# Attention in a two-layer block: values as 64-column weights with the turned probabilities moving, and the division by the sum ahead of the turn

**Trace summary.** The page is one execution under the profiler, slowest core; times in us unless marked ns, Lnnn a source line. Parts: engine busy times, 40 slices in busy tenths (PEclk is TensorE's granted clock), DMA queues, the critical chain, the costliest instruction groups (busy, mean ns, idle before and its releaser), DMA issues. The chain is left out here.

```text
span 2213.6 us, 36119 instructions
## 1 busy us (share of the span) xinstructions
PE 2048.8 (93%) x13672; PEld 1781.1 (80%) x13672; DVE 1492.5 (67%) x2231; ACT 1041.9 (47%) x1731; POOL 473.6 (21%) x429
## 2 busy tenths in 40 slices
PE   5999999999999999999999999488888989989998
PEld 4678888888888988888888888376766878878787
DVE  5658867868868868778778785477755545545453
ACT  2446555555646556556456453111115535445353
POOL 3002212212212222222122123100003313223231
PEclk9889999999999999999999999789988999999999
DMA  3000000000000000000000001300010000000000
GB/s 106 20 15 1 15 20 15 1 21 16 1 21 15 1 21 15 1 20 16 1 20 15 1 6 51 127 1 1 0 34 1 1 11 1 1 11 1 10 1 11
DMA packets 23189, 35.86 MB, mean 16 GB/s; under 512 B 4448, under 2 KB 19968, under 8 KB 22784
## 3 DMA queue, kind: packets, MB, share of 16 engines
q1 hardware_dynamic: 23040, 33.62, 4.6%
HBM read 31.52 MB, written 2.10 MB: 15 GB/s over the span
## 5 line engine op out<-in xcount | busy, mean ns | idle before, releaser
L833 DVE SCALAR_TENSOR_TENSOR conv<-piece,w,conv 128x1022 f32<-128x1022 f32 (+2 forms) x480 | 613.7, 1279 | 65.7 <-ACT conv L748 51.0
L76 PE MATMUL piece<-xnT_hi,w_hi 128*128 128x512 f32 x768 | 325.0, 423 | 0.5 <-DVE w_lo L843 0.5
L78 PE MATMUL piece<-xnT_hi,w_lo 128*128 128x512 f32 x768 | 308.7, 402 | 0.0
L77 PE MATMUL piece<-xnT_lo,w_hi 128*128 128x512 f32 x768 | 306.7, 399 | 0.0
L748 ACT ACTIVATE conv<-piece,w 128x1024 f32<-128x1024 f32 x160 | 177.5, 1109 | 216.5 <-PE piece L78 215.7
L1745 DVE TENSOR_REDUCE at_nm<-at_S 128x1 f32<-128x128 f32 (+3 forms) x256 | 124.8, 489 | 192.9 <-PE at_S L1566 190.4
L971 POOL TENSOR_TENSOR rs<-rs,minus_half 128x8 f32<-128x8 f32 x64 | 104.7, 1636 | 695.0 <-DVE rs L908 695.0
L1692 ACT ACTIVATE at_P<-at_S,at_nm 128x128 f32<-128x128 f32 (+3 forms) x256 | 134.7, 526 | 201.1 <-DVE at_nm L1745 200.0
L759 ACT ACTIVATE conv<-conv 128x1024 f32<-128x1024 f32 x160 | 168.7, 1054 | 30.6 <-DVE conv L833 27.3
L1590 PE MATMUL at_O<-at_vin,at_PT 128*128 128x64 f32 x1280 | 172.6, 266 | 5.3 <-DVE at_o L1756 5.3
L78 PEld LDWEIGHTS piece<-xnT_hi,w_lo 128*128 128x128 f32 x768 | 147.3, 192 | 35.8
(11 more groups left out here) (257 smaller groups left out, 4283.1 us busy)
## 6 DMA issues: line engine op xcount, KB each, us to landing
w<-in_w_pack SPq DMA_DIRECT2D x16, 778.0 KB, 4.2
conv<-in_x SPq DMA_DIRECT2D x8, 512.0 KB, 5.4
conv<-in_d_w SPq DMA_DIRECT2D x2, 1024.0 KB
wo<-in_w_out SPq DMA_DIRECT2D x8, 256.0 KB, 2.7
mi_ew<-in_expert_w SPq DMA_DIRECT2D x1, 2048.0 KB
conv<-in_woT SPq DMA_DIRECT2D x1, 2048.0 KB, 16.3
out<-acc SPq DMA_DIRECT2D x4, 512.0 KB, 3.1
conv<-in_wq_up SPq DMA_DIRECT2D x1, 1024.0 KB, 12.0
```

The source lines that it names most:

```text
L76: pe.matmul(out, w[0], x[0], start=first, stop=False)
L77: pe.matmul(out, w[0], x[1], start=False, stop=False)
L78: return pe.matmul(out, w[1], x[0], start=False, stop=last)
L833: dve.scalar_tensor_tensor(dst, piece[slot][:, :, 0:T - k], tap_w(u, ch, TAPS - 1 - k), dst, ALU.mult, ALU.add)\
```

**Starting point.**

| | before |
|---|---|
| time, median of 3 runs | 2218.57 us (2211.92 to 2223.34) |
| span of the profiled execution | 2213.6 us |
| PE busy over the span | 2048.8 us (93%) |
| PEld busy | 1781.1 us (80%) |
| DVE busy | 1492.5 us (67%) |
| ACT busy | 1041.9 us (47%) |
| POOL busy | 473.6 us (21%) |
| granted clock of TensorE, mean | 0.961 |
| in 1850 to 1864 us, of 14.00 us: PE, PEld, DVE, ACT, POOL | 13.81, 12.22, 7.72, 8.32, 5.14 us |

**Reference program.**

```python
q_c = _rmsnorm(x @ wq_down.T, q_norm_w)
kv_c = _rmsnorm(x @ wkv_down.T, kv_norm_w)      # KV_RANK = 64
kv_up = (kv_c @ wkv_up.T).reshape(bs, seq_len, H, NOPE + VDIM)
k_nope, v = (kv_up[..., :NOPE], kv_up[..., NOPE:])
...
scores = jnp.einsum('bqhd,bkhd->bhqk', q, k) * scale
scores = jnp.where(causal[None, None], scores, -jnp.inf)
probs = jax.nn.softmax(scores.astype(jnp.float32), axis=-1).astype(q.dtype)
out = jnp.einsum('bhqk,bkhv->bqhv', probs, v).reshape(bs, seq_len, H * VDIM)
return out @ wo.T
```

**Change tried.** The causal part of a head's probabilities now has a buffer of its own (10 blocks of 128x128, two heads' worth), and so has the turned one, in the space of x that attention does not use. At step n VectorE divides head (n-4)/4 when the step begins a head: a reciprocal of its four sums and one multiplication for each of its four blocks of rows. TensorE then turns by key block j instead of query block i (unit n-5, lag 6 for the copies), so that a turned key block holds all its queries side by side. `vin` of key block j is the weight, 64 columns, and the turned P moves, 512 to 128 columns; the two heads of a pair write the lower and the upper half of at_O's partitions, and the four key blocks accumulate there at steps 12, 13, 14 and 14 of the pair. ScalarE copies at_O to oT directly. The buffer `o`, its division and its turn are gone.

```diff
-            divide = {8 * pr + 7 + CH: pr for pr in range(APAIRS)}
-            turn_out = {min(8 * pr + 10 + CH, UNITS + CH): pr for pr in range(APAIRS)}
-            for n in range(UNITS + CH + 1):
-                yield n, unit(n), unit(n - 2), unit(n - 3), unit(n - 4), divide.get(n), turn_out.get(n)
+            def head(n):
+                return n // CH if 0 <= n < UNITS and n % CH == 0 else None
+
+            applied = {}
+            for pr in range(APAIRS):
+                for j, late in enumerate((12, 13, 14, 14)):
+                    applied.setdefault(8 * pr + late, []).append((pr, j))
+            kept = {8 * pr + 15: pr for pr in range(APAIRS)}
+            for n in range(UNITS + CH + 4):
+                yield n, unit(n), head(n - 4), unit(n - 5), unit(n - 6), applied.get(n, ()), kept.get(n)
...
             def turn(b, n):
-                pe.wait_ge(s.at_exp, b * UNITS + n + 1)
+
+                h, j = n // CH, n % CH
+                if j == 0:
+                    pe.wait_ge(s.at_P, b * AH + h + 1)
                 if n >= 2:
-                    evacuated(b, n - 2)
-                for j in range(n % CH + 1):
-                    mm = pe.transpose(psT[n % 2][:, j * 128:(j + 1) * 128], PR[n % 3][:, j * 128:(j + 1) * 128], m.ident[:, :])
+                    evacuated(b, (n - 2) // CH, (n - 2) % CH)
+                for i in range(j, CH):
+                    mm = pe.transpose(psT[n % 2][:, (i - j) * 128:(i - j + 1) * 128], scored_block(PR[h % 2], i, j, 1), m.ident[:, :])
                 mm.then_inc(s.at_turned, 1)
 
-            def values(b, n):
-                evacuated(b, n)
-                if n % 8 == 0 and n:
-                    pe.wait_ge(s.at_o, b * APAIRS + n // 8)
-                i = n % CH
-                at = n % 8 * KVR
-                for j in range(i + 1):
-                    mm = pe.matmul(psO[:, at:at + KVR], PT[n % 3][:, j * 128:(j + 1) * 128], vin[:, j, :],
-                                   start=(j == 0), stop=(j == i))
+            def values(b, pr, j):
+
+                for hh in range(2):
+                    evacuated(b, 2 * pr + hh, j)
+                if j == 0 and pr:
+                    pe.wait_ge(s.at_oT, b * APAIRS + pr)
+                for hh in range(2):
+                    mm = pe.matmul(psO[hh * KVR:(hh + 1) * KVR, j * 128:T], vin[:, j, :], turned_block(PT[hh], j),
+                                   start=(j == 0), stop=(j == CH - 1))
                 mm.then_inc(s.at_pv, 1)
-
-            def turn_out(b, pr):
-                pe.wait_ge(s.at_o, b * APAIRS + pr + 1)
-                pe.wait_ge(s.at_sin, b * APAIRS + min(pr + 3, APAIRS))
-                for i in range(CH):
-                    mm = pe.transpose(psQ[1][:, i * 128:(i + 1) * 128], o[:, i, :, :].rearrange("p h r -> p (h r)"), m.ident[:, :])
-                mm.then_inc(s.at_oT_ready, 1)
...
+            def divide(b, h):
+
+                of_head = [x[:, h // 2 % 2, h % 2, :] for x in (sm, rc)]
+                dve.wait_ge(s.at_exp, b * UNITS + (h + 1) * CH)
+                dve.reciprocal(of_head[1], of_head[0]).then_inc(s.at_rc, 1)
+                dve.wait_ge(s.at_rc, b * AH + h + 1)
+                for i in range(CH):
+                    p = scored_block(PR[h % 2], i)
+                    mm = dve.tensor_scalar(p, p, of_head[1][:, i:i + 1], None, ALU.mult)
+                mm.then_inc(s.at_P, 1)
+
+            def step(b, n, made, divided, _, left, __, ___):
+                if left is not None and left % CH == 0:
+                    h = left // CH
                     dve.wait_ge(s.at_turned, b * UNITS + left + 1)
-                    dve.tensor_copy(PT[left % 3][:, :], psT[left % 2][:, :]).then_inc(s.at_evD, 1)
+                    if h >= 2:
+                        dve.wait_ge(s.at_pv, (b * APAIRS + h // 2 - 1) * CH + 1)
+                    dve.tensor_copy(turned_block(PT[h % 2], 0), psT[left % 2][:, :]).then_inc(s.at_evD, 1)
                 if made is not None:
                     w = (n % CH + 1) * 128
                     dve.wait_ge(s.at_s_ready, b * UNITS + n + 1)
...
                 if divided is not None:
-                    par = divided % 2
-                    dve.wait_ge(s.at_exp, b * UNITS + divided * 8 + 8)
-                    dve.reciprocal(rc[:, par, :, :], sm[:, par, :, :]).then_inc(s.at_rc, 1)
-                    dve.wait_ge(s.at_rc, b * APAIRS + divided + 1)
-                    dve.wait_ge(s.at_pv, b * UNITS + divided * 8 + 8)
-                    if divided:
-                        dve.wait_ge(s.at_oT_ready, b * APAIRS + divided)
-                    dve.tensor_tensor(o[:, :, :, :].rearrange("p i h r -> p h i r"),
-                                      psO[:, :].rearrange("p (h i r) -> p h i r", h=2, i=CH),
-                                      rc[:, par, :, :, None].to_broadcast([128, 2, CH, KVR]), ALU.mult).then_inc(s.at_o, 1)
+                    divide(b, divided)
```

More of the change, by code:

```diff
@@ L1471, in attention @@
     UNITS = AH * CH
+    CAUSAL = 128 * CH * (CH + 1) // 2
     with ExitStack() as ctx:
@@ L1492, in attention @@
         qT = [split(f"at_qT{i}", [128, T]) for i in range(2)]
-        PR = [sb(f"at_P{i}", [128, T]) for i in range(3)]
-        PT = [sb(f"at_PT{i}", [128, T]) for i in range(3)]
+        PR = [sb(f"at_P{i}", [128, CAUSAL]) for i in range(2)]
+        spare = m.x[:, CH:, :].rearrange("p t d -> p (t d)")
+        PT = [spare[:, i * CAUSAL:(i + 1) * CAUSAL] for i in range(2)]
         nm, sm, rc = (sb(f"at_{n}", [128, 2, 2, CH]) for n in ("nm", "sm", "rc"))
-        o = sb("at_o", [128, CH, 2, KVR])
         psS = [ctx.enter_context(nc.psum_tensor(f"at_S{i}", [128, 512], F32)) for i in range(3)]
@@ L1502, in attention @@
                  "at_g1", "at_q_ready", "at_cos", "at_sin", "at_qsum", "at_q_hi", "at_qT", "at_s_ready",
-                 "at_nm", "at_exp", "at_turned", "at_evA", "at_evD", "at_pv", "at_rc", "at_o",
-                 "at_oT_ready", "at_oT", "at_out_ready", "at_sg", "at_fin", "at_stored")
+                 "at_nm", "at_exp", "at_rc", "at_P", "at_turned", "at_evA", "at_evD", "at_pv",
+                 "at_oT", "at_out_ready", "at_sg", "at_fin", "at_stored")
         block = ctx.enter_context(nc.Block())
@@ L1513, in unit, with scored_block, turned_block @@
                 return n if 0 <= n < UNITS else None
-            divide = {8 * pr + 7 + CH: pr for pr in range(APAIRS)}
-            turn_out = {min(8 * pr + 10 + CH, UNITS + CH): pr for pr in range(APAIRS)}
-            for n in range(UNITS + CH + 1):
-                yield n, unit(n), unit(n - 2), unit(n - 3), unit(n - 4), divide.get(n), turn_out.get(n)
+            def head(n):
[7 more added lines that the diff above has]
+                yield n, unit(n), head(n - 4), unit(n - 5), unit(n - 6), applied.get(n, ()), kept.get(n)
         STEPS = list(steps())
         AHEAD = 2
+        def scored_block(t, i, j=0, tiles=None):
+            at = 128 * (i * (i + 1) // 2 + j)
+            return t[:, at:at + 128 * (i + 1 - j if tiles is None else tiles)]
+        def turned_block(t, j):
+            at = 128 * (j * CH - j * (j - 1) // 2)
+            return t[:, at:at + 128 * (CH - j)]
         def of_pair(t, n):
@@ L1551, in queries @@
                     wait(pe, s.at_sin, b * APAIRS + pr)
-                    if pr >= 3:
-                        pe.wait_ge(s.at_oT, b * APAIRS + pr - 2)
                     mm = split_matmul(pe, psQ[1][:, :], [w[:, pr, :] for w in wqs2], [x[:, :] for x in qin])
@@ L1567, in scores, with evacuated @@
                     .then_inc(s.at_s_ready, 1)
-            def evacuated(b, n):
-                if n % CH == CH - 1:
-                    pe.wait_ge(s.at_evD, b * AH + n // CH + 1)
+            def evacuated(b, h, j):
+                if j == 0:
+                    pe.wait_ge(s.at_evD, b * AH + h + 1)
                 else:
-                    pe.wait_ge(s.at_evA, b * AH * (CH - 1) + n // CH * (CH - 1) + n % CH + 1)
+                    pe.wait_ge(s.at_evA, (b * AH + h) * (CH - 1) + j)
             def turn(b, n):
-                pe.wait_ge(s.at_exp, b * UNITS + n + 1)
+                h, j = n // CH, n % CH
+                if j == 0:
+                    pe.wait_ge(s.at_P, b * AH + h + 1)
@@ L1618, in first_queries, with step @@
                 queries(b, 1)
-            def step(b, n, made, turned, _, applied, __, turned_out):
+            def step(b, n, made, _, turned, __, applied, ___):
                 if n % CH == CH - 1 and n // CH + 2 < AH:
@@ L1626, in step @@
                     turn(b, turned)
[L1627 to L1630, removed]
+                for pr, j in applied:
+                    values(b, pr, j)
             def output(half):
@@ L1682, in _, with step @@
             act.activation(wqs2[0][:, :, :], wqs[:, :, :], ACT.Copy).then_inc(s.at_w_hi, 1)
-            def step(b, n, made, _, left, __, ___, turned_out):
-                if left is not None and left % CH < CH - 1:
-                    w = (left % CH + 1) * 128
```

(27 more changed lines are left out.)

**Effect.** New time over old: 1.0844, so slower.

The changed kernel took 2406.82 us (median of 4 runs, 2398.81 to 2410.15) against 2218.52 us before: 1.0844 times as long, 95% interval 1.081 to 1.0878, or 188 us more. The prediction of 2268 us had the side right and the size wrong.

What follows compares the result with a forecast made beforehand. TensorE was taken to bound attention: 4.1 us of standstill a pair against 2.7 us given back is 1.4 us, 45 us over 32 pairs, plus some 5 us of drain, giving 2268 us, 8 in 10 between 2230 and 2310.

Steps and rivals of the forecast that it cites:

- a loop: Attention, each head: scores, maximum, rope, division, then the turn; division lands 2.8 to 3.5 us after scores, TensorE's work fills 0.6 to 1.5.
- the size of the loop's cost: TensorE's standstill before the turn in attention: about 2.0 us a head, 4.1 us a pair.
- shorter products and the missing turn of the output: TensorE in attention: values fall from 4.2 to 2.4 us a pair, and the output's turn saves 0.44 us more.
- the price of the division: VectorE, each head: 1.3 us for scaling four blocks of P, 0.3 us for the reciprocal and its semaphore.
- the clock of TensorE: TensorE in attention: value passes priced at full clock, at most 0.12 us each; no term for a lower clock.
- the 50 us predicted: Net loss in attention: 1.4 us a pair, 45 us over 32 pairs, and some 5 us for the longer drain.
- what the change gives back: TensorE in attention: 2.7 us a pair, about 88 us over 32 pairs if all were on the path.
- waiting for the division of the output: TensorE in attention: some 0.5 us of waiting, counted per pair of heads as saved.
- the stretch that the prediction read: One pair of heads in attention, 1850.83 to 1864.74, lasting 13.9 us; TensorE was said to hardly rest there.
- The overlap of the two heads itself: Value passes onto alternating column halves: twelve took 2.83 us at half clock, so at most 0.12 us each at full clock.
- the strongest case for a faster kernel: Attention: VectorE's division overlaps TensorE's work, stalls shrink under 1 us a head, about 2185 us; chance of faster 0.14.

**Why the side was right and the size wrong.**

**Main cause: the division stands on TensorE's path.** The prediction said that dividing P ahead of the turn makes a loop (the first scores of the next head, their maximum, the rope, which is the pair of products with cosines and sines, then the division, and only then the turn of the head before) in which TensorE stands still. That holds. In the changed kernel the turn waited 166.3 us for the divided P, 2.6 us a head. With the same divisions written to a buffer that nobody reads, so that TensorE waits for the exponentials alone, the kernel took 2251.75 us in place of 2406.82 us: 155 of the 188 us lost come from where the division stands, with all that the waits bring with them; the causes below are parts of it or of the gain set against it, and do not add to it.

**The step that failed: the size of the loop's cost.** The prediction let TensorE stand still for about 2.0 us a head, 131 us in all, and took every other duration at full clock. The runs showed 166 us of waiting, and beside it a lower clock, put at nothing in the sum, that cost some 96 us more. TensorE's time in attention adds up so: it was busy 545.9 us in place of 506.3, and stood still for 183.6 us in place of 31.3. With the division left out it was busy 449.7 us at a clock of 0.98. So the shorter products and the missing turn of the output took off 57 us, and the same matmuls at the lower clock put 96 us on: an estimate from these busy times. Together, 166 us of waits, less 14 us of other standing still, plus 96 us, less 57 us, make 191 us; the profiled spans differ by 192 us.

**Missed: the price of the division.** The prediction took 1.3 us a head for the four multiplications, from a like operation measured while GpSimd was idle. In the changed kernel they took 2.3 us (1115 + 342 + 408 + 475 ns), or 2.1 us from the start of the first to the end of the last. The rope's product, just ahead of the division, releases GpSimd's addition, and VectorE's first block did not end before that addition had. With the addition held back until after the division the first block took 286 ns, all four 1.27 us from start to end, which is the price that the prediction had, and the kernel 2308.3 us. Of these 98 us, 53 us are the shorter wait; the granted clock rose too, from 0.84 to 0.90 in 1900 to 2200 us, and TensorE's busy time fell by 48 us.

The Trainium skill, page SBUF — State Buffer, section "Who interferes with whom", states that a VectorE instruction in a two-port mode and a GpSimd instruction exclude each other for the whole of an instruction, and that tensor_scalar can enter such a mode. The trace agrees: in the changed kernel 1151 to 1307 ns beside the addition (56 heads), 285 to 289 ns without one (8 heads).

**Missed: the clock of TensorE.** After a wait of 2.8 us the granted clock was 0.50 for the next 3 us, four transposes took 1.11 us where they take 0.66 us at full clock, and in 1900 to 2200 us the mean was 0.84 against 0.98 before. The proof that this costs by itself: with 20 useless transposes in each wait the clock stayed at 0.99 and the kernel took 2346.99 us, 60 us less, although in 60 of 64 heads the transposes lasted longer than the wait. Without its 1280 transposes (141 us) TensorE was busy 453 us in attention there, in place of 545.9 us. With the later addition and 12 transposes together it took 2285.49 us. So the two missed costs are worth at least 121 of the 188 us. What is left, 70 us over the kernel before, holds some time of the transposes too; that it comes near the 50 us predicted is in part luck, as the gain in the sum was too large.

**Missed: what the change gives back.** The prediction counted 2.7 us a pair of heads, 88 us, if all lay on the path. With no division at all the kernel took 2188.02 us, 23 us less than the kernel before beside it (15 to 29 us by its interval). Of the 88 us, 72 were shorter products and the missing turn of the output; TensorE's busy time fell by 57 us. The values of a pair take 2.6 us, not 2.4, and behind each of their three groups the next scores or query matmul takes 0.20 us longer than its like (0.32 us against 0.12 us), where in the kernel before it took at most 0.06 us longer. The other 16 us were 0.5 us a pair of waiting for the division of the output. They were not there to be won: in the stretch that the prediction read TensorE was busy for 13.81 of 14.00 us, and its waits for that division were 8.7 us in the whole kernel. And without the division 38 us went into a new wait, the turn for ScalarE's copy of the turned block two units back. In the changed kernel itself that wait does not show; there TensorE stands still for P. The overlap of the two heads itself came as predicted: the 4 passes of 512 columns took 1.01 us.

The Trainium skill, page TensorEngine Tiling (Array Packing), section "Key Properties", says that a change of tiling mode drains TensorE. That fits the 0.20 us behind each group of 64-column weights; no run here separates a drain from another cause of it.

**The other side.** The stalls did not shrink to under 1 us a head, as the strongest case for a faster kernel wanted; they were 2.6 us. And even with the division off TensorE's path its work held the kernel back: VectorE takes the next maximum after it, ScalarE rounds q after that exponential, and the next head's scores waited 35.4 us for the result. Taking the division away altogether was worth 59 us more.

What stays open: how much of the 59 us is VectorE's time and how much the order in which it serves the maximum; no run moved the division within VectorE's list.

**What to carry to other kernels.**

Before moving work ahead of a step of the limiting engine, follow the loop that it closes through the other engines' fixed order and count what the limiting engine has left to do meanwhile; an engine that is 67% busy can still be the one waited for. Price the new work in the place where it will stand: what starts at the same moment on GpSimd, and at which clock TensorE resumes after the wait. A wait of 2 to 3 us in every head costs more than itself: here at least 60 us over 64 heads. Before counting time to be won from a wait, read how long the limiting engine stands still there: a chain of waits can run through another engine while this one works.

**What the runs showed of the hardware that was not expected.**

- VectorE's float32 multiplication by a per-partition scalar, both sides in SBUF, does not end while a GpSimd addition that began before it runs: for 128 columns 1151 to 1307 ns beside the addition, ending 0.08 to 0.09 us after it each time, and 285 to 289 ns without one. VectorE's copy of 512 columns from PSUM took 691 to 694 ns beside GpSimd's work and 683 to 693 ns without.
- TensorE's granted clock fell to 0.50 after a wait of only 2.8 us and stayed there for about 3 us of work; useless transposes in the wait kept it at 0.99 and paid for themselves with 60 us left over.
- Behind a group of matmuls with 64-column weights in both halves of the array, the next full matmul took 0.32 us in the chain of waits, where its like took 0.12 us. The ends of matmuls are modelled in the profile, so the split between the group and what follows it is rough.
